# Moving the first group's scores into the fourth batch's feed-forward

## The chip, the cores and the metric

The kernel runs on one core of a Trainium2 chip. The metric is the device time of the whole program in microseconds, as a median of several runs of each kernel. The profile is of one separate execution, with a time of its own.

## The reference

The input x has 4 batches of 512 rows and 128 features. The block is a feed-forward, an attention and the same feed-forward again, each on a layer-normalised input and added to x (the feed-forwards by half):

```
x = x + 0.5 * ffn(layernorm(x), W1, b1, W2, b2, scale)
x = x + attn(layernorm(x), w_attn, b_attn, w_proj, b_proj)
x = x + 0.5 * ffn(layernorm(x), W1, b1, W2, b2, scale)
```

The feed-forward goes from 128 to 512 features and back, with a GELU between. Both of its weights get a correction for each batch, made of outer products of rows 1 to 16 of the normalised batch, times scale. The attention has 16 heads of 8 features, is causal over the 512 rows of a batch, and takes a softmax of scores scaled by the root of 8.

## The kernel before, in words

Five engines run lists of their own, which wait for each other by semaphores. The order of every list is written out by hand; nothing is planned at run time. B = 4 is the number of batches; a batch is four tiles of 128 rows.

**First feed-forward and QKV.** In stage s = 0 to 3 PE runs up(0, s) (line 789: four matmul chunks into the PSUM banks 3 to 6, each followed on ACT by a GELU, line 668), then down(0, s) (line 800: four parts in bank 7). Beside this stand the transposes of the normalised rows (line 776) and the matmuls q, k and v (lines 826, 834, 838) of the batch before. DVE makes the corrected weights two batches ahead (up_weights and down_weights), adds the residual, takes the statistics of the second layer norm, waits for POOL's power (rstd_of) and writes the normalised rows xn. ACT copies the transposed rows and evacuates q and k twice each (qk, line 671): once in float32 and once in bfloat16.

**Splitting.** q and k are each split into three bfloat16 parts, so that bfloat16 matmuls over 48 rows (six products of eight features) give float32 scores. split_q and split_k (line 356) have three steps: subtract, cast, subtract. DVE splits q of batch 0; POOL splits all the others. SP writes the parts to DRAM (line 416) and reads them back one quad of heads at a time, with the heads arranged by partition (load_quad, line 430). A semaphore qk_in per quad says that its rows have landed.

**Attention.** There are 16 groups: four batches of four quads. For a group the scores are computed twice. First PE computes them in ten chunks (s_tile, line 866) into a ring of four PSUM banks (banks 0 to 3), and DVE takes the row maxima of each chunk (maxima, line 1159), after which the bank is free. POOL splits the maxima into bfloat16 parts (split_max), PE transposes them ("M"), ACT copies them (max_rows) and SP loads them as three further rows beside q (load_max). Then PE computes the scores again, transposed and with the maxima subtracted (line 890, in banks 4 to 6), ACT takes the exponentials (line 709), POOL masks the diagonals (line 594), and PE multiplies with v (pv, line 924, in bank 7). This runs as a pipeline: in the step of one group PE issues the scores of that group between the second scores of the group two back and the v products of the group three back. The order within a step is in the lists EVEN, ODD and LAST.

**Around the change.** In the stage of batch 3 PE runs up, three parts of down, two score chunks of group 0, the last part of down, and then the QKV of batches 1 (v only), 2 and 3 with the other eight chunks between. The scores of group 1 follow, and before group 2 PE waits for all evacuations of q and k (qk_evac) and all of v (v_ok), as the banks 4 to 7 held them. On DVE, split_q of batch 0 stands at the end of stage 1, behind the weights of batch 3 and xn of batch 1. The first two chunks of maxima stand ahead of the residual of batch 3, the others behind xn of batch 3, with the v rows of batches 2 and 3 between. POOL splits q and k of batch 1 after xn of batch 3. ACT evacuates q and k of batch 3 before it copies the maxima of group 0.

**Last feed-forward.** It follows the attention, with the same functions and f = 1, and is bound by PE's matmuls.

Of the kernel before, what the change touches and what calls it, by code (L numbers as in the profile page):

```python
# [23 lines left out]
ACT = mybir.ActivationFunctionType  # L24
# [13 lines left out]
def macaron_program(nc, x, w_attn, b_attn, w_proj, b_proj, W1, b1, W2, b2, scale, out):  # L38
# [19 lines left out]
    with ExitStack() as ctx:  # L58
# [91 lines left out]
        q_ps, k_ps, v_ps = (([PS[:, n, :]] * (B - 2) + [PS[:, m, :]] * 2) for n, m in ((2, 4), (1, 5), (2, 6)))  # L150
        tq_ps = [PS[:, 0, :]] * (B - 2) + [PS[:, 3, :], PS[:, 7, :]]
# [226 lines left out]

        def tiles(t, b):
            return t[:, bass.ds(b * NT, NT), :]  # L380
# [105 lines left out]
        def _(pool):  # L486
# [72 lines left out]
            pool.wait_ge(ln_done, ln(1, B - 1) + 1)  # L559
            split_k(pool, 1)  # L560
            split_q(pool, 1)
# [35 lines left out]
            pool.wait_ge(v_ok, B)  # L597
            pool.wait_ge(vst_set, 3)
# [11 lines left out]
            split_q(pool, B - 2)  # L610
            late = iter([(split_k, 0), (split_k, 1), (split_k, 2), (split_q, 0), (split_q, 1), (split_q, 2)])
            for n, (b, j) in enumerate(((0, 2), (0, 3), (1, 0), (1, 1), (1, 2))):
                split_max(*back(b, j, 1))
                stage_v(*back(b, j, 2))
# [27 lines left out]
        def _(act):  # L642
# [20 lines left out]
            def gelu(g):  # L663

                need(act, ffn2_done, g - 1)
                for i in range(HB):
                    act.wait_ge(h_done, HB * g + i + 1)
                    act.activation(hT[:, g % 2, i, :], h_ps[:, i, :], ACT.Gelu, bias=b_cols[:, i:i + 1]  # L668
# [14 lines left out]

            transposed_weight(0, w1T, w1_ps)
            x_for_ffn(0, 0)
            transposed_weight(1, w2T, w2_ps)
            x_for_ffn(0, 1)
            transposed_weight(2, b_cols, b_ps)

            act.wait_ge(wT_ok, 3)  # L690
            for s in range(B + 1):
                if s < B:
                    gelu(s)
                if s + 2 < B:
                    x_for_ffn(0, s + 2)
                if s == 1:

                    act.wait_ge(b_ok, 2)
                if s >= 1:
                    x_transposed(ln(1, s - 1), tq_ps[s - 1], xT_qkv[:, :], v_done, s - 1)  # L700
                    qk(s - 1)
# [10 lines left out]
            def max_rows(b, j):  # L712
# [5 lines left out]
                act.activation(nmaxT[:, j % 2, :], bank[0:12, 0:T], ACT.Copy).then_inc(mT_ok, 1)  # L718

# [19 lines left out]
            over_batches(act, attention)  # L739
# [17 lines left out]
        def _(pe):  # L757
# [19 lines left out]
            def transposes(kind, b):  # L777
# [3 lines left out]
                if (kind, b) == (2, 0):  # L781

                    pe.wait_ge(s_max, S_CHUNKS * NQ)
                bank = tq_ps[b] if kind == 1 else t_ps[kind // 2]
# [4 lines left out]
            def up(f, b):  # L789
# [36 lines left out]
            def q(b):  # L826
# [3 lines left out]
                if b < B - 2:  # L830
                    need(pe, v_ok, b)
# [443 lines left out]
```

## Time and profile before

| | us |
|---|---|
| median of 3 runs (234.26 to 234.66) | 234.36 |
| the profiled execution | 234.53 |
| its span | 232.8 |
| PE busy | 203.7 (87%) |
| DVE busy | 194.2 (83%) |
| ACT busy | 143.3 (62%) |
| POOL busy | 106.0 (46%) |
| maxima on DVE, L1159, 256 instructions | 116.0 |

The span runs from the first to the last instruction of the profile; 1.7 us of the execution lie around it. The busy shares are means over stages with different limits: PE is busy in the two feed-forwards, DVE in the attention. The busy time of a matmul covers its pipeline, so neighbouring matmuls overlap. In a timeline, each row has the start, the busy time, the engine, the line, the operation with its operands, and how many alike were merged; in brackets stands how long the engine was idle before, and on what.

### The profile page before, as it was taken

What the parts mean: (1) busy time and instruction counts of PE and PEld (TensorE: products, weight loads), DVE (VectorE), ACT (ScalarE), POOL (GpSimd) and SP (SyncE); (2) the same over time, 40 slices, a digit from 0 to 9 for tenths busy, and PEclk for the clock granted to TensorE, in tenths of its full rate; (3) what the DMA queues carried; (4) which work ended last, traced back from release to release, by engine and by line L of the source; (5) the groups of instructions that cost most, each with busy time, mean ns of one, the idle gap of its engine ahead of it and who ended that gap; (6) DMA issues with size and microseconds to landing.
All of it is one profiled execution on the core that took longest, in us unless ns stands there. A gap on an engine that the chain in (4) does not pass through costs nothing.

```text
span 232.8 us, 5961 instructions
## 1 busy us (share of the span) xinstructions
PE 203.7 (87%) x1734; PEld 106.4 (46%) x1734; DVE 194.2 (83%) x776; ACT 143.3 (62%) x255; POOL 106.0 (46%) x211
## 2 busy tenths in 40 slices
PE   0597999988956998998899999999998999999993
PEld 0457668465412332433343433434334344479663
DVE  4889969708799989999999999999999998837611
ACT  2262463624136877887769778688887796840540
POOL 3534314102948758777644355246442686403000
PEclk9999999999975579999999999999999999999999
DMA  6653200754344502551211122022200023202411
GB/s 186 165 180 94 93 0 0 244 161 139 131 143 150 185 13 69 178 189 53 71 54 44 43 69 70 2 69 68 70 2 2 1 91 109 79 3 47 137 45 45
DMA packets 21055, 20.33 MB, mean 87 GB/s; under 512 B 2086, under 2 KB 19884, under 8 KB 21036
## 3 DMA queue, kind: packets, MB, share of 16 engines
q1 hardware_dynamic: 20208, 19.57, 26.8%
q10 hardware_dynamic: 828, 0.53, 0.8%
q8 instruction: 9, 0.15, 0.3%
q14 instruction: 10, 0.08, 0.1%
HBM read 12.52 MB, written 7.37 MB: 85 GB/s over the span
## 4 chain that ended last, share of the span: by engine, by line
PE 57%; DVE 20%; issue 8%; DMA 5%; POOL 4%; SPq 2%; ACT 2%; DVEq 0%; POOLq 0%; ACTq 0%
PE PS L924 13%; PE PS L866 11%; DVE PS L1159 10%; PE PS L820 10%; PE PS L798 7%; PE PS L890 6%; DVE nmax L1159 4%; DMA x_sb<-in_L_attn_x 2%; PE PS L949 2%; PE PS L786 2%; PE PS L908 2%; DVE xn L1067 1%; DMA k_rows<-kp 1%; PE PS L845 1%; SPq L416 1%
## 5 line engine op out<-in xcount | busy, mean ns | idle before, releaser
L1159 DVE CUSTOM_DVE_ANT_0 PS<-PS,causal 128x512 f32<-128x512 f32 (+3 forms) x256 | 116.0, 529 | 9.6 <-PE PS L866 9.4
L709 ACT ACTIVATE PT<-PS 128x512 f32<-128x512 f32 x160 | 86.5, 597 | 19.3 <-PE PS L890 18.0
L866 PE MATMUL PS<-kb,qb 48*128 48x512 bf16 (+3 forms) x256 | 56.0, 323 | 6.8 <-DVE nmax L1159 3.9
L594 POOL TENSOR_SCALAR_AFFINE_SELECT PT<-PT 128x512 f32<-128x512 f32 x64 | 39.5, 639 | 44.3 <-ACT PT L709 44.0
L890 PE MATMUL PS<-qb,kb 51*128 51x128 bf16 (+3 forms) x256 | 54.5, 315 | 1.4 <-DMA qb<-nmaxT 1.1
L924 PE MATMUL PS<-PT,v_st 128*32 128x256 f32 (+2 forms) x640 | 51.2, 397 | 2.1 <-ACT yT_raw L723 1.7
L866 PEld LDWEIGHTS PS<-kb,qb 48*128 48x128 bf16 x256 | 18.8, 97 | 44.2 <-DVE nmax L1159 28.1
L1159 DVE DVE_READ_ACCUMULATOR2_ANT nmax<- 128x1 f32 x256 | 36.3, 142 | 0.0
L507 POOL TENSOR_TENSOR rstd<-var_eps,mhalf 128x4 f32<-128x4 f32 x12 | 12.4, 1035 | 46.8 <-DVE var_eps L1057 46.7
L820 PEld LDWEIGHTS PS<-w2e,hT 128*128 128x128 f32 x256 | 30.0, 192 | 2.0 <-issue 1.8
L820 PE MATMUL PS<-w2e,hT 128*128 128x128 f32 x256 | 30.6, 275 | 0.0
L798 PE MATMUL PS<-xT,w1e 128*128 128x512 f32 x64 | 29.0, 596 | 0.0
L668 ACT ACTIVATE hT<-PS,b_cols 128x512 f32<-128x512 f32 x32 | 20.9, 692 | 8.5 <-PE PS L798 7.9
L890 PEld LDWEIGHTS PS<-qb,kb 51*128 51x128 bf16 x256 | 17.9, 96 | 9.8 <-issue 2.9
L924 PEld LDWEIGHTS PS<-PT,v_st 128*32 128x32 f32 x640 | 13.1, 108 | 20.2 <-issue 14.1
L1067 DVE TENSOR_SCALAR xn<-x_sb,mv,rstd 128x128 f32<-128x128 f32 x48 | 17.7, 442 | 3.5 <-POOL rstd L507 3.4
L798 PEld LDWEIGHTS PS<-xT,w1e 128*128 128x128 f32 x64 | 11.7, 190 | 12.6 <-issue 12.2
L657 ACT ACTIVATE xT<-PS 128x512 f32<-128x512 f32 x8 | 4.8, 602 | 16.6 <-PE PS L786 16.6
L1118 DVE SCALAR_TENSOR_TENSOR x_sb<-PS,x_sb 128x512 f32<-128x512 f32 x8 | 5.5, 687 | 10.5 <-PE PS L820 10.5
L1104 DVE SCALAR_TENSOR_TENSOR w2e<-even_bc,odd_s,w2T 128x128 f32<-128x128 f32 x32 | 12.8, 462 | 0.0
L1050 DVE BATCH_NORM_STATS2 stats<-x_sb 128x6 f32<-128x128 f32 x48 | 10.4, 280 | 2.5 <-DMA x_sb<-in_L_attn_x 2.3
L718 ACT ACTIVATE nmaxT<-PS 12x512 bf16<-12x512 bf16 x16 | 9.4, 585 | 5.1 <-PE PS L908 4.8
(92 smaller groups left out, 194.7 us busy)
## 6 DMA issues: line engine op xcount, KB each, us to landing
even_bc<-even_rows SPq DMA_DIRECT2D x8, 512.0 KB, 3.6
qb<-q_rows SPq DMA_DIRECT2D x32, 96.0 KB, 2.3
kb<-k_rows SPq DMA_DIRECT2D x32, 96.0 KB, 2.4
q_rows<-qp SPq DMA_DIRECT2D x4, 384.0 KB, 2.6
k_rows<-kp SPq DMA_DIRECT2D x4, 384.0 KB, 3.0
x_sb<-in_L_attn_x SPq DMA_DIRECT2D x4, 256.0 KB, 5.7
q_rows<-qp SPq DMA_DIRECT2D x4, 256.0 KB, 2.9
k_rows<-kp SPq DMA_DIRECT2D x4, 256.0 KB, 3.1
```

Of the source, the lines that this page charges most:

```text
L507: pool.tensor_tensor(rstd[:, n % 2, :], var_eps[:, n % 2, :], mhalf[:, :], ALU.pow).then_inc(ln_rstd, 1)
L594: pool.affine_select(out=part, in_=part, compare_op=ALU.is_ge, fill=0.0, base=0, pattern=[[0, 4], [1, P]], channel_multiplier=-1).then_inc ...
L668: act.activation(hT[:, g % 2, i, :], h_ps[:, i, :], ACT.Gelu, bias=b_cols[:, i:i + 1]).then_inc(gelu_done, 1)
L709: act.activation(PT[:, j % 2, c * 512:(c + 1) * 512], e_bank(j, c), ACT.Exp).then_inc(exp_done, 1)
L798: pe.matmul(h_ps[:, i, :], w1e[:, g % 2, i * P:(i + 1) * P], xT[:, g % 2, :]).then_inc(h_done, 1)
L820: last = pe.matmul(bank[:, t * P:(t + 1) * P], hT[:, g % 2, i, t * P:(t + 1) * P], w2e[:, g % 2, i * P:(i + 1) * P], start=(f == 1 and i = ...
L866: return pe.matmul(dst, rows_of(qb, hh, j, ROWS)[:, i * P:w], rows_of(kb, hh, j, ROWS)[:, 0:w])
L890: return pe.matmul(e_bank(j2, c)[:, off:off + w], rows_of(kb, hh, j2, ROWS + 3)[:, kblk * P:(kblk + 1) * P], rows_of(qb, hh, j2, ROWS + 3) ...
L924: last = pe.matmul(y_ps[32 * hh:32 * hh + 32, lo:hi], v_st[:, j % 2, kblk, hh, :], PT[:, j % 2, off + lo:off + hi], start=(n == 0 and j % ...
L1067: last = dve.tensor_scalar(xn[:, b, i, :], src[:, b * NT + i, :], mv[:, n % 2, i, 0:1], rstd[:, n % 2, i:i + 1], ALU.subtract, ALU.mult)
L1104: last = dve.scalar_tensor_tensor(out=rows(w2e[:, g % 2, :]), in0=e[:, i, :].rearrange("p (q r) -> p r q", r=4), scalar=odd_s[:, g % 2, 4 ...
L1159: return dve.tensor_tensor_reduce(out=src, in0=src, in1=causal[:, T - src.shape[1]:T], scale=-1.0, scalar=-NEG, op0=ALU.add, op1=ALU.min, ...
```

## The change

PE's list in the stage of batch 3 now has the chunks of group 0 from the end of up on, between the parts of down and the QKV of batch 2. v of batch 1 moves ahead of the last up chunk. The QKV of batch 3 moves into the steps of group 1 (transposes, q, k) and group 2 (v). Between the score chunks of these two groups PE issues pairs of matmuls whose result nobody reads (`warm`: a 128 by 128 identity times itself, 512 columns wide, in bfloat16). The PSUM banks are dealt out anew so that banks 0 to 3 are free for the ring: the fourth up chunk of batch 3 goes to bank 4 behind the first GELU, and q, k, v and the transposed rows of batches 2 and 3 use banks 4 to 7. DVE's, POOL's and ACT's lists follow. On DVE split_q of batch 0 moves ahead of the weights of batch 3. POOL splits q and k of batch 1 after xn of batch 2 and waits for the last v rows later. ACT copies the maxima of group 0 ahead of the QKV of batch 3. DVE adds the last v rows within group 2. In the diff, the functions exps and max_rows on ACT, which only move up, are left out.

```diff
--- before.py
+++ after.py
@@ -147,8 +147,9 @@
         b_ps = PS[:, 2, 0:HB + 2]
         even_ps = PS[:, 1, :].rearrange("p (k c) -> p k c", c=C)
 
-        q_ps, k_ps, v_ps = (([PS[:, n, :]] * (B - 2) + [PS[:, m, :]] * 2) for n, m in ((2, 4), (1, 5), (2, 6)))
-        tq_ps = [PS[:, 0, :]] * (B - 2) + [PS[:, 3, :], PS[:, 7, :]]
+        q_ps, k_ps, v_ps = (([PS[:, n, :]] * (B - 2) + [PS[:, m, :]] * 2) for n, m in ((2, 6), (1, 4), (2, 5)))
+        k_ps[B - 1], v_ps[B - 1] = PS[:, 5, :], PS[:, 7, :]
+        tq_ps = [PS[:, 0, :]] * (B - 2) + [PS[:, 5, :], PS[:, 7, :]]
         ring_ps = PS[:, 0:4, :]
         e_ps = PS[:, 4:7, :]
         y_ps = PS[:, 7, :]
@@ -376,6 +377,16 @@
         def split_k(eng, b, steps=range(3)):
             split(eng, b, kf, kp, kr, k_split, 4, steps)
 
+        def h_bank(g, i):
+
+            return PS[:, (4, 5, 6, 4)[i], :] if g == B - 1 else h_ps[:, i, :]
+
+        def h_before(g, i):
+
+            if g != B - 1:
+                return HB * (g - 1) + i + 1
+            return HB * g + 1 if i == HB - 1 else HB * (g - 1) + i + 2
+
         def tiles(t, b):
             return t[:, bass.ds(b * NT, NT), :]
 
@@ -556,9 +567,10 @@
                         pool.memset(v_st[:, n, :, :, 16 * n + HD], 1.0).then_inc(vst_set, 1)
                 if s == 1:
                     split_k(pool, 0)
-            pool.wait_ge(ln_done, ln(1, B - 1) + 1)
-            split_k(pool, 1)
-            split_q(pool, 1)
+                if s == B - 2:
+                    pool.wait_ge(ln_done, ln(1, s) + 1)
+                    split_k(pool, 1)
+                    split_q(pool, 1)
 
             def split_max(b, j):
 
@@ -594,8 +606,6 @@
                     pool.affine_select(out=part, in_=part, compare_op=ALU.is_ge, fill=0.0, base=0,
                                        pattern=[[0, 4], [1, P]], channel_multiplier=-1).then_inc(p_masked, 1)
 
-            pool.wait_ge(v_ok, B)
-            pool.wait_ge(vst_set, 3)
 
             def attention(b, steps=range(QUADS)):
                 for j in steps:
@@ -608,9 +618,13 @@
             split_max(0, 0)
             split_k(pool, B - 2)
             split_q(pool, B - 2)
+            pool.wait_ge(v_ok, B - 1)
+            pool.wait_ge(vst_set, 3)
             late = iter([(split_k, 0), (split_k, 1), (split_k, 2), (split_q, 0), (split_q, 1), (split_q, 2)])
             for n, (b, j) in enumerate(((0, 2), (0, 3), (1, 0), (1, 1), (1, 2))):
                 split_max(*back(b, j, 1))
+                if n == 1:
+                    pool.wait_ge(v_ok, B)
                 stage_v(*back(b, j, 2))
                 for half in range(2):
                     mask_p(*back(b, j, 2), [0] if half == 0 else [1, 2, 3])
@@ -665,7 +679,7 @@
                 need(act, ffn2_done, g - 1)
                 for i in range(HB):
                     act.wait_ge(h_done, HB * g + i + 1)
-                    act.activation(hT[:, g % 2, i, :], h_ps[:, i, :], ACT.Gelu, bias=b_cols[:, i:i + 1]
+                    act.activation(hT[:, g % 2, i, :], h_bank(g, i), ACT.Gelu, bias=b_cols[:, i:i + 1]
                                    ).then_inc(gelu_done, 1)
 
             def qk(b):
...
@@ -696,26 +727,11 @@
                 if s == 1:
 
                     act.wait_ge(b_ok, 2)
+                if s == B:
+                    max_rows(0, 0)
                 if s >= 1:
                     x_transposed(ln(1, s - 1), tq_ps[s - 1], xT_qkv[:, :], v_done, s - 1)
...
@@ -736,7 +752,9 @@
                                 step(at[0])
                         elif at and not (step is y_out and at[1] % 2 == 0):
                             step(*at, *args)
-            over_batches(act, attention)
+            attention(0, [2, 3])
+            with act.Fori(1, B) as b:
+                attention(b)
 
 
             attention(B, [0])
@@ -781,21 +799,24 @@
                 if (kind, b) == (2, 0):
 
                     pe.wait_ge(s_max, S_CHUNKS * NQ)
+                if (kind, b) == (1, B - 2):
+
+                    pe.wait_ge(gelu_done, HB * (B - 1) + 2)
                 bank = tq_ps[b] if kind == 1 else t_ps[kind // 2]
                 for i in range(NT):
                     last = pe.transpose(bank[:, i * P:(i + 1) * P], xn[:, b, i, :], ident[:, :])
                 last.then_inc(t_done, 1)
 
-            def up(f, b):
+            def up(f, b, parts=range(HB)):
                 g = B * f + b
                 pe.wait_ge(xT_ok, ln(2 * f, b) + 1)
                 if f == 1 and b == 0:
 
                     pe.wait_ge(exp_done, E_CHUNKS * NQ)
-                for i in range(HB):
-                    need(pe, gelu_done, HB * (g - 1) + i + 1)
+                for i in parts:
+                    need(pe, gelu_done, h_before(g, i))
                     pe.wait_ge(w1_ok, HB * g + i + 1)
-                    pe.matmul(h_ps[:, i, :], w1e[:, g % 2, i * P:(i + 1) * P], xT[:, g % 2, :]).then_inc(h_done, 1)
+                    pe.matmul(h_bank(g, i), w1e[:, g % 2, i * P:(i + 1) * P], xT[:, g % 2, :]).then_inc(h_done, 1)
 
             def down(f, b, parts=range(HB)):
 
@@ -829,10 +850,16 @@
                 need(pe, qk_evac, 4 * (b - 1) + 2)
                 if b < B - 2:
                     need(pe, v_ok, b)
+                elif b == B - 2:
+                    pe.wait_ge(gelu_done, HB * (B - 1) + 3)
                 pe.matmul(q_ps[b], wqk_by_dim[:, 0:C], xT_qkv[:, :]).then_inc(qk_done, 1)
 
             def k(b):
                 need(pe, qk_evac, 4 * b)
+                if b == B - 2:
+                    pe.wait_ge(gelu_done, HB * B)
+                elif b == B - 1:
+                    pe.wait_ge(v_ok, b)
                 pe.matmul(k_ps[b], wqk_by_dim[:, C:2 * C], xT_qkv[:, :]).then_inc(qk_done, 1)
 
             def v(b):
@@ -952,13 +979,25 @@
             PARTS = {"V": pv, "M": max_transposes, "Y": y_transposes,
                      "YT": proj_transposes, "PROJ": proj}
 
-            def attention(b, steps=range(QUADS)):
+            def warm(bank, v_last=False):
+
+                if bank == 4:
+                    pe.wait_ge(qk_evac, 4 * (B - 1))
+                else:
+                    pe.wait_ge(xT_ok, ln(1, B - 1) + 1)
+                    pe.wait_ge(v_ok, B if v_last else B - 1)
+                for n in range(2):
+                    pe.matmul(PS[:, bank, :], ident_b[:, :], view(ident_b[:, :], [[0, NT], [1, P]]))
+
+            def attention(b, steps=range(QUADS), between={}):
                 for j in steps:
                     for what in STEPS[j]:
                         at, part = back(b, j, later(what)), what.rstrip("0123456789")
                         if part == "S":
                             if at or back(b, j, 2):
                                 scores(at, back(b, j, 2), int(what[1:]))
+                            if (j, what) in between:
+                                between[j, what]()
                             continue
                         if at is None:
                             continue
@@ -983,31 +1022,39 @@
                     k(s - 1)
 
 
-            up(0, B - 1)
-            down(0, B - 1, (0, 1, 2))
+            up(0, B - 1, (0, 1, 2))
+            v(B - 3)
+            up(0, B - 1, (3,))
+            scores((0, 0), None, 0)
             pe.wait_ge(qk_evac, 4 * (B - 2))
-            scores((0, 0), None, 0)
             scores((0, 0), None, 1)
+            down(0, B - 1, (0,))
+            pe.wait_ge(v_ok, B - 2)
+            scores((0, 0), None, 2)
+            down(0, B - 1, (1,))
+            scores((0, 0), None, 3)
+            down(0, B - 1, (2,))
+            scores((0, 0), None, 4)
+            scores((0, 0), None, 5)
             down(0, B - 1, (3,))
-            v(B - 3)
+            scores((0, 0), None, 6)
             transposes(1, B - 2)
             q(B - 2)
+            scores((0, 0), None, 7)
             k(B - 2)
-            pe.wait_ge(v_ok, B - 2)
-            scores((0, 0), None, 2)
-            scores((0, 0), None, 3)
+            scores((0, 0), None, 8)
             v(B - 2)
-            scores((0, 0), None, 4)
-            transposes(1, B - 1)
-            for c in range(5, S_CHUNKS):
-                scores((0, 0), None, c)
-                if c in (5, 6, 7):
-                    {5: q, 6: k, 7: v}[c](B - 1)
-            attention(0, [1])
-
+            scores((0, 0), None, 9)
+            attention(0, [1], {(1, "S0"): lambda: warm(4), (1, "S1"): lambda: warm(4), (1, "S2"): lambda: warm(4),
+                               (1, "S3"): lambda: warm(4), (1, "S4"): lambda: transposes(1, B - 1),
+                               (1, "S5"): lambda: warm(4), (1, "S6"): lambda: q(B - 1), (1, "S7"): lambda: warm(4),
+                               (1, "S8"): lambda: k(B - 1), (1, "S9"): lambda: warm(4)})
+
+            pe.wait_ge(qk_evac, 4 * B)
+            attention(0, [2], {(2, "S0"): lambda: warm(7), (2, "S1"): lambda: v(B - 1),
+                               (2, "S7"): lambda: warm(7, True), (2, "S9"): lambda: warm(7, True)})
             pe.wait_ge(v_ok, B)
-            pe.wait_ge(qk_evac, 4 * B)
-            attention(0, [2, 3])
+            attention(0, [3])
             with pe.Fori(1, B) as b:
                 attention(b)
 
@@ -1200,30 +1247,33 @@
 
             for s in range(B):
                 if s == B - 1:
-
-                    maxima(0, 0, 0)
-                    maxima(0, 0, 1)
+                    v_rows(s - 2)
+                    for c in range(6):
+                        maxima(0, 0, c)
                 residual(0, s, x_sb, x1_sb)
                 dve.wait_ge(ffn_res, s + 1)
                 ln_statistics(1, s, x1_sb)
+                if s == 1:
+                    split_q(dve, 0)
                 if s + 2 < B:
                     up_weights(0, s + 2)
                 if s == B - 1:
-                    v_rows(s - 2)
+                    for c in (6, 7):
+                        maxima(0, 0, c)
                 normalised(1, s, x1_sb)
                 if s + 2 < B:
                     down_weights(0, s + 2)
                 if s == 1:
-                    split_q(dve, 0)
-                if 0 < s < B - 1:
-                    if s < B - 2:
-                        v_rows(s - 1)
-            for c in range(2, S_CHUNKS):
-                if c == 5:
-                    v_rows(B - 2)
-                maxima(0, 0, c)
-            v_rows(B - 1)
-            attention(0, [1, 2, 3])
+                    v_rows(0)
+            maxima(0, 0, 8)
+            v_rows(B - 2)
+            maxima(0, 0, 9)
+            attention(0, [1])
+            for c in range(S_CHUNKS):
+                if c == 3:
+                    v_rows(B - 1)
+                maxima(0, 2, c)
+            attention(0, [3])
             with dve.Fori(1, B) as b:
                 attention(b)
```

## Rows read from the trace of the kernel before

**Rows 1.** The table of stages: start:end, length, busy time of each engine, clock, DMA.

```profile
46.40:66.41 20.01, 16.35 (x95) 9.97 (x93) 12.33 (x49) 5.38 (x9) 6.82 (x7) 1.00 0.50 157
...
66.41:73.67 7.26, 4.29 (x20) 1.35 (x22) 7.25 (x34) 4.15 (x6) 6.36 (x10) 0.56 0.18 62
...
96.47:190.00 93.53, 86.82 (x962) 35.56 (x958) 91.52 (x402) 74.93 (x142) 49.86 (x115) 1.00 0.19 57
```

**Rows 2.** The timeline of DVE.

```profile
33.72 1.14 DVE L1094 SCALAR_TENSOR_TENSOR w1e<-even_bc,odd_s,w1T 128x128 f32<-128x128 f32 x4
...
34.77 3.45 DVE L1067 TENSOR_SCALAR xn<-x_sb,mv,rstd 128x128 f32<-128x128 f32 x4
...
39.56 0.69 DVE L364 TENSOR_TENSOR qr<-qf,qp 128x512 f32<-128x512 f32 x1
...
45.28 1.12 DVE L1067 TENSOR_SCALAR xn<-x_sb,mv,rstd 128x128 f32<-128x128 f32 x4 [1.12 <-POOL rstd L507]
...
51.97 0.70 DVE L1159 CUSTOM_DVE_ANT_0 PS<-PS,causal 128x512 f32<-128x512 f32 x1 [5.57 <-PE PS L866]
...
65.81 0.69 DVE L1124 TENSOR_TENSOR v_all<-PS,bv_bc 128x512 f32<-128x512 f32 x1
...
75.69 0.73 DVE L1159 CUSTOM_DVE_ANT_0 PS<-PS,causal 128x512 f32<-128x512 f32 x1
...
84.37 0.57 DVE L1159 CUSTOM_DVE_ANT_0 PS<-PS,causal 128x384 f32<-128x384 f32 x1 [0.71 <-PE PS L866]
...
197.81 3.11 DVE L1094 SCALAR_TENSOR_TENSOR w1e<-even_bc,odd_s,w1T 128x128 f32<-128x128 f32 x4
```

**Rows 3.** The chain of waits: start, length, what.

```profile
44.41 3.08 DMA k_rows<-kp
...
48.89 2.53 DMA kb<-k_rows
```

**Rows 4.** The timeline of PE.

```profile
42.18 1.10 PE L832 MATMUL PS<-xT_qkv,wqk_by_dim 128*128 128x512 f32 x2 [0.51 <-DVE v_all L1124]
...
43.97 3.60 PE L798 MATMUL PS<-xT,w1e 128*128 128x512 f32 x8
...
47.63 2.84 PE L820 MATMUL PS<-w2e,hT 128*128 128x128 f32 x24
...
51.56 0.39 PE L866 MATMUL PS<-kb,qb 48*128 48x512 bf16 x2 [1.09 <-DMA kb<-k_rows]
...
51.88 1.16 PE L820 MATMUL PS<-w2e,hT 128*128 128x128 f32 x8
...
52.87 1.06 PE L845 MATMUL PS<-wattn,xT_qkv 128*128 128x128 f32 x8
...
55.05 1.12 PE L832 MATMUL PS<-xT_qkv,wqk_by_dim 128*128 128x512 f32 x2 [0.69 <-ACT xT_qkv L657]
```

**Rows 5.** The table of stages for PE alone: busy, then clock, DMA.

```profile
65.00:66.00 1.00, 0.00 (x0) 1.00 1.01 343
...
67.00:68.00 1.00, 0.65 (x2) 0.61 0.10 35
...
76.00:78.00 2.00, 2.00 (x20) 0.50 0.88 304
...
84.00:85.00 1.00, 1.00 (x16) 0.86 0.00 0
```

**Rows 6.** The timeline of SP's queue.

```profile
43.10 2.24 SPq L416 DMA_DIRECT2D k_rows<-kp  x3
```

**Rows 7.** The timeline of POOL.

```profile
34.80 1.16 POOL L364 TENSOR_TENSOR kr<-kf,kp 128x512 f32<-128x512 f32 x1 [0.17 <-ACT kp L681]
...
36.73 1.16 POOL L370 TENSOR_TENSOR kp<-kr,kp 128x512 bf16<-128x512 f32 x1
...
196.43 3.82 POOL L512 TENSOR_TENSOR x_sb<-x_sb,b_bc 128x512 f32<-128x512 f32 x3
```

**Rows 8.** The timeline of ACT.

```profile
67.67 0.69 ACT L680 ACTIVATE qf<-PS,bqs 128x512 f32<-128x512 f32 x1 [7.68 <-DMA q_rows<-qp]
```

More of the change, by code:

```diff
@@ L682, in qk @@
                                    ).then_inc(qk_evac, 1)
[L684 to L701, printed above, removed]
             def exps(b, j, chunks):
@@ L718, in max_rows @@
                 act.activation(nmaxT[:, j % 2, :], bank[0:12, 0:T], ACT.Copy).then_inc(mT_ok, 1)
+            transposed_weight(0, w1T, w1_ps)
+            x_for_ffn(0, 0)
+            transposed_weight(1, w2T, w2_ps)
+            x_for_ffn(0, 1)
+            transposed_weight(2, b_cols, b_ps)
+            act.wait_ge(wT_ok, 3)
+            for s in range(B + 1):
+                if s < B:
+                    gelu(s)
+                if s + 2 < B:
+                    x_for_ffn(0, s + 2)
+                if s == 1:
+                    act.wait_ge(b_ok, 2)
+                if s == B:
+                    max_rows(0, 0)
+                if s >= 1:
+                    x_transposed(ln(1, s - 1), tq_ps[s - 1], xT_qkv[:, :], v_done, s - 1)
+                    qk(s - 1)
             def y_out(b, j):
@@ L1208, in _ @@
                 ln_statistics(1, s, x1_sb)
+                if s == 1:
+                    split_q(dve, 0)
                 if s + 2 < B:
```

## The prediction, made before the changed kernel was run

> **What bounds the kernel now.** I read the page first (busy shares, the clock line), then a table of stages, then the timeline of each engine around the change, last the chain of waits for what gates the first scores. The table of stages is cut where DVE begins a group of score maxima. A group costs DVE some 7.25 us (66.41 to 73.67: 7.25 busy of 7.26), and from 96.47 to 190 DVE is busy 91.52 of 93.53 us [rows 1]. So from the second group on the kernel runs at DVE's pace: whatever moves DVE's start of that group moves the end. Before it, from 46.40 to 66.41, DVE is busy only 12.33 of 20.01 us [rows 1]: 7.7 us idle. 5.57 us of that is one wait, from the normalisation of batch 2 (ends 46.3) to the first maxima at 51.97 [rows 2]; the rest is small waits between chunks of the first group, among the QKV of batches 2 and 3. PE could not give the first scores earlier for two reasons: the quad's k rows landed only at 51.42 [rows 3], and three parts of the fourth down projection stand ahead of them [rows 4].
>
> A second loss is PE's clock: full at 66, 0.61 in 67 to 68 after an idle microsecond at 65, half at 76 to 78, and back at 84 to 85 [rows 5]. DVE feels it as one wait of 0.71 before 84.37 [rows 2].
>
> **The change, part by part.** Terms are of the profiled execution, 234.53 us: the span of 232.8 and 1.7 around it, 0.17 above the median of 234.36.
>
> *Loads.* split_q of batch 0 on DVE started at 39.56 [rows 2], behind the weights of batch 3 and xn of batch 1, and SP wrote q, then k (first k issue 43.10 [rows 6]), the last k write being issued at 44.41 and landing at 47.48 [rows 3]; the k load landed at 51.42, 3.9 later. Now split_q follows the statistics, where odd_s and the four w1e began: w1e at 33.72 [rows 2], odd_s an estimated 0.2 ahead of it, so about 33.5. Its three operations need 1.9. POOL's split of k runs from 34.80 and its last operation starts at 36.73 and takes 1.16 [rows 7], so k is ready at 37.9 and q is out before it. Three k issues take 1.3 to the last start (43.10 to 44.41), the landing 3.1, the load 3.9: 37.9 + 1.3 + 3.1 + 3.9 = 46.2. Bounds: 51.4 if nothing is won, 46.0 if writes land a little sooner. PE asks for it at 48.3, so 2 us of slack hide this end.
>
> *DVE beside POOL.* xn of batch 1 took 3.45 beside POOL's split of k [rows 2, 7], against 1.12 for the same four at 45.28 [rows 2]; w1e took 3.11 (197.81) beside POOL's additions at 196.43 [rows 2, 7]. One DVE operation gets through per POOL operation. The order changes which DVE operations are caught (the last of split_q and two operations of the weights instead of three of xn; the POOL power at 33.6 left w1e at 1.14 [rows 2]), not how long: about 2.3 us both ways. xn of batch 1 then ends near 40.1, and PE wants it at 40.2; the v rows still end near 42.0 and PE's q(1) at 42.18, which waited 0.51 for them [rows 4], stays. Bounds: 0.5 better (w1e not held), 0.75 worse (none gets through). I take 0.
>
> *PE in the fourth feed-forward.* up starts at 43.97 and its eight passes take 3.60 with the tail of the last [rows 4], so 0.86 a chunk. Three chunks to 46.55, v(1) 0.9 (1.06 with its tail [rows 4]) to 47.45, fourth chunk to 48.3; it waits for the first GELU (46.3; ACT begins them after the evacuation of batch 1), which is earlier. Scores 0 and 1: two matmuls in 0.39 [rows 4], to 48.7. Down part 0 with its bias matmul 1.17 to 49.9, S2 to 50.1, part 1 (0.95: 24 matmuls in 2.84 [rows 4]) to 51.0, S3 51.2, part 2 52.15, S4 and S5 (0.3 each with the extra tile) 52.75, part 3 53.7. In the old order the eight of part 3 began at 51.88 and ended at 52.95 [rows 4]: 0.75 later now. Then S6, transposes of batch 2, the 0.69 gap for ACT's copy [rows 4], q, S7, k, S8, v, S9 to about 58.95.
>
> *DVE in the same stretch.* 0.65 per 512-wide chunk, 0.77 per 384+128, 0.77 per 256 pair. S0 at 48.6, six chunks to 54.0 with gaps of 1.8 in all, residual and statistics to 56.0, S6 and S7 while POOL makes rstd, xn to 58.7, S8 59.5, v rows of batch 2 60.1 (0.6 each, 65.81 to 66.41 [rows 2]), S9 60.9. Before, the second group could begin at 66.41; now at 60.9: 5.5 earlier, of which 0.6 is the v rows of batch 3, which come back in group 2.
>
> *Second group: new PE work in line.* PE waits until 61.0 for the ring bank that S9's maxima free, then issues in order S2 to S9, five pairs of unread matmuls (0.4 a pair, taken from the score pair's 0.39; 0.8 at half clock), the max transposes, the transposes of batch 3 (0.45), q and k (0.95 each): 0.2 + 0.2 + 4x0.3 + 2x0.25 + 5x0.4 + 0.5 + 0.45 + 1.9 = 7.0, to 68.0, against DVE's 7.25. PE's order, not its sum, makes DVE wait: S7 stands behind q (0.25) and S9 behind k (0.33). Behind k, ACT evacuates two copies (0.69 in the row [rows 8], the next starting 0.1 before the end) from 67.6 to 68.75, and PE's third group waits for them (qk_evac): S0 is readable at 69.2, DVE free at 68.65: 0.53. In group 2 the pair after S0 and v(3) (0.9) after S1 make DVE wait 0.15 + 0.65. Sum 1.9; from below 0 if PE runs ahead of the ring, from above 3.5 if ACT's copies and v each cost their full length. ACT takes the max rows of group 0 before the copies of batch 3, so the bias-of-max load goes out at 63.5 and lands before 67; the old 7.68 wait of ACT for a q write [rows 8] is gone, as those writes go out at 51 to 54. POOL's splits of batch 1 move to 46.4 to 52.6, where POOL idled, and its splits of batch 2 still end with the group. SP's list is the same.
>
> *Sum.* The thirteen chunks from 66.41 to the S3 of group 2 at 75.69 [rows 1, 2] took 9.3. Now 60.9 + 9.3 + 0.6 (v rows) + 1.9 = 72.7: 3.0 earlier. With the clock full, the 0.71 before 84.37 goes: 3.7. What follows is DVE's pace, unchanged. 234.36 - 3.7 = **230.6 us**.
>
> **The clock, weighed.** PE was busy for all of 76 to 78 at half clock, with both kinds of score matmul, and it rose only at 84 to 85, after the value matmuls had begun [rows 5]. The Trainium skill (TensorE: Matmul & The Clock Gate, What's actually happening) says that the half clock is the default and that a busy PE is what releases it. By that rule the crowded second group and all behind it keep the full clock, 230.6. The row differs from it, as PE was busy there and the clock stayed at half, so the first rival below, 231.3, keeps a chance.
>
> **Rivals.**
> 1. *The clock falls in group 2*, where after v(3) only scores run until the pair behind S7. For: 76 to 78 [rows 5]. Against: it starts from full clock, with q, k and v shortly before. Group 2 itself does not suffer (before, at half clock, DVE's first wait on PE of weight in it and after it is the 0.71 of 84.37 [rows 2]), but that 0.7 stays: 231.3.
> 2. *PE's extra work hides in the ring*: the 1.9 is 0: 228.7. For: 7.0 of PE against 7.25 of DVE. Against: q, k and the wait for the evacuation stand in line just where four banks are used up.
> 3. *The loads do not come earlier* (the writes wait on something not seen): scores at 51.5 instead of 48.3 shift everything by 3.2 less small gaps: 233.7. Against: POOL's k parts were ready at 37.9 while the write came at 43.10.
> 4. *Slower: the clock falls in the second group's start*, when PE waits for S9's maxima (59.8 to 61.0). The 6.4 us of PE work from 61.0 to the end of k become 12.8, S0 of group 2 is readable at 75.6 against 73.67, pair and v(3) cost another 2.3 and the v rows 0.6: 239. If the clock comes back on the way, the loss shrinks; it decides the sign once more than 4 us of that work run at half. For: the drop at 67 came after an idle stretch [rows 5]. Against: that one held a whole microsecond with no matmul at all (65 to 66) and little on either side; here unread matmuls fill half of it.
>
> **How the numbers follow.** Forecast 0.55 (its own range 229.4 to 231.4), rival 1 0.16, rival 2 0.14, rival 3 0.06, rival 4 0.09. For 8 in 10: from 228.6 (most of rival 2) to 232.2 (rival 1, with DVE's port at its worst of 0.75). 0.2%, 0.47 us, is what a measurement tells from no change. Faster: all but rival 4, less a little of rival 3: 0.90. Same 0.03, slower 0.07 (a part of rival 4 ends faster).
>
> **What would show it.** k load of quad 0 landed near 46; DVE's first maxima at 48.6, group 1's first at 60.9, S3 of group 2 at 72.7; waits of DVE on PE of about 2 us in groups 1 and 2 and none of 0.7 in group 3; granted clock 1.00 throughout 58 to 90. Wrong if the first maxima come after 50, if group 1 lasts over 9.5 us on DVE, or if the clock column shows 0.5 before 70.

## The result: 234.4 to 231.9 us

The changed kernel takes 231.91 us in the median (231.68 to 232.01) against 234.42 for the kernel before on the same chip; the ratio of the two is 0.9896, with a 95% interval of 0.988 to 0.9912. That is 2.5 us faster, where 3.7 were forecast: inside the range of 228.6 to 232.2, close to its upper end. The profiled execution has a span of 230.1 us, against 232.8. Every ratio is of the runs that are not over 1.5% above the fastest of their kernel, while medians and ranges are of all runs.

Groups are counted from one here: the second group is group 1 of the prediction. S0 to S9 are the ten score chunks of a group. The table of stages of the changed kernel, cut as in [rows 1] where DVE begins a group of maxima (start:end, length, busy time of PE, weight loads, DVE, ACT and POOL, clock, DMA):

```profile
61.07:70.65 9.58, 8.99 (x40) 2.85 (x40) 7.88 (x35) 4.28 (x7) 7.01 (x12) 1.00 0.39 132
70.65:79.22 8.57, 7.15 (x60) 2.77 (x58) 7.92 (x34) 7.61 (x14) 4.79 (x9) 1.00 0.23 76
79.22:86.40 7.18, 6.28 (x73) 2.22 (x76) 7.18 (x35) 5.72 (x11) 5.03 (x11) 1.00 0.11 33
86.40:93.90 7.50, 6.73 (x85) 2.39 (x78) 7.40 (x35) 6.54 (x13) 5.25 (x12) 1.00 0.40 131
93.90:187.40 93.50, 86.82 (x959) 35.53 (x958) 91.49 (x401) 74.91 (x142) 49.68 (x115) 1.00 0.18 54
```

The second group's maxima begin at 61.07 instead of 66.41 [rows 1]: 5.34 us earlier. The clock column is 1.00 throughout. But the second group now lasts 9.58 us on DVE instead of 7.26 [rows 1], 2.32 longer, and the third 8.57 instead of 7.25 (73.67, the end of the second in [rows 1], to 80.92 in the trace of before), of which 0.6 is the moved v rows. The fourth group is 0.82 shorter (7.18 against 8.00), since the 0.71 wait of [rows 2] is gone. The rest is nearly the same: the last row lasts 93.50, that of before 93.53 [rows 1]. -5.34 + 2.32 + 1.32 - 0.82 is -2.52; the small rest comes with the fifth group and the tail.

What the second group waits for, in DVE's timeline of the changed kernel (start, busy, engine, line, operation, and in brackets the idle time before it with the engine that ended it; CUSTOM_DVE_ANT_0 takes the maxima of a chunk):

```profile
48.54 0.70 DVE L1206 CUSTOM_DVE_ANT_0 PS<-PS,causal 128x512 f32<-128x512 f32 x1 [0.49 <-PE PS L893]
...
66.88 0.57 DVE L1206 CUSTOM_DVE_ANT_0 PS<-PS,causal 128x384 f32<-128x384 f32 x1 [0.50 <-PE PS L893]
...
69.12 0.43 DVE L1206 CUSTOM_DVE_ANT_0 PS<-PS,causal 128x256 f32<-128x256 f32 x1 [0.50 <-PE PS L893]
...
70.65 0.70 DVE L1206 CUSTOM_DVE_ANT_0 PS<-PS,causal 128x512 f32<-128x512 f32 x1 [0.66 <-POOL nmax_r L583]
...
72.81 0.70 DVE L1206 CUSTOM_DVE_ANT_0 PS<-PS,causal 128x512 f32<-128x512 f32 x1 [0.65 <-PE PS L893]
...
74.03 0.69 DVE L1206 CUSTOM_DVE_ANT_0 PS<-PS,causal 128x512 f32<-128x512 f32 x1
```

All the long waits are on PE. The one at 70.65 carries POOL's name, but the POOL result that this instruction waits for was ready at 62.3; PE's chunk, begun at 70.12, is what came last. The three waits that end at 66.88, 69.12 and 70.65 are 1.66 of the 2.32 us. Nearly all of the rest is busy time: DVE is busy for 7.88 us in the second group instead of 7.25. A 512-wide chunk takes 0.65 from start to start where the next is ready (61.07 to 61.72), but 0.76 where the next comes late (70.65 to 71.41). The chunk at 70.12 stood behind this (PE's timeline, the same columns, in the changed kernel):

```profile
61.28 0.39 PE L893 MATMUL PS<-kb,qb 48*128 48x512 bf16 x1
61.60 0.61 PE L990 MATMUL PS<-ident_b 128*128 128x512 bf16 x2
62.13 0.39 PE L893 MATMUL PS<-kb,qb 48*128 48x512 bf16 x1
62.45 0.61 PE L990 MATMUL PS<-ident_b 128*128 128x512 bf16 x2
62.99 0.39 PE L935 MATMUL PS<-ident_b,nmax_p 128*12 128x128 bf16 x4
...
67.31 0.39 PE L893 MATMUL PS<-kb,qb 48*128 48x256 bf16 x2
67.63 1.12 PE L863 MATMUL PS<-xT_qkv,wqk_by_dim 128*128 128x512 f32 x2
68.69 0.39 PE L893 MATMUL PS<-kb,qb 48*128 48x256 bf16 x2
...
70.12 0.39 PE L893 MATMUL PS<-kb,qb 48*128 48x512 bf16 x1 [0.50 <-ACT kp L695]
```

From 61.28 to 69.62 PE does not pause. L990 is the unread matmuls: a pair holds the list for 0.53 (61.60 to 62.13). A lone score chunk between other matmuls holds it for 0.32 (61.28 to 61.60). The chunk behind k (L863) starts at 68.69, ACT's two copies of k end at 70.06, and only then may the third group start.

### The profile page after: what moved, and what is told of

Read it like the earlier page. It is cut to its first block, busy times and chain, and to the rows that moved or that the text cites. A ratio compares the mean times of both kernels' runs of the same rounds, so it can differ in the third digit from the quotient of the medians.

```text
span 230.1 us, 6004 instructions
## 1 busy us (share of the span) xinstructions
PE 205.6 (89%) x1754; PEld 106.5 (46%) x1754; DVE 194.6 (85%) x776; ACT 144.1 (63%) x255; POOL 106.3 (46%) x211
## 4 chain that ended last, share of the span: by engine, by line
PE 64%; DVE 19%; issue 6%; ACT 4%; POOL 4%; DMA 2%; DVEq 0%; SPq 0%; POOLq 0%; ACTq 0%
PE PS L951 13%; PE PS L893 11%; PE PS L841 11%; PE PS L819 10%; DVE PS L1206 8%; PE PS L917 5%; DVE nmax L1206 3%; PE PS L807 2%; DMA x_sb<-in_L_attn_x 2%; PE PS L976 2%; POOL PT L606 2%; PE PS L935 2%; PE PS L855 1%; DVE xn L1114 1%; PE PS L863 1%
## 5 line engine op out<-in xcount | busy, mean ns | idle before, releaser
L893 PE MATMUL PS<-kb,qb 48*128 48x512 bf16 (+3 forms) x256 | 54.2, 301 | 4.9 <-DVE nmax L1206 3.4
L917 PE MATMUL PS<-qb,kb 51*128 51x128 bf16 (+3 forms) x256 | 52.7, 301 | 0.3 <-ACT PT L704 0.2
L951 PE MATMUL PS<-PT,v_st 128*32 128x256 f32 (+2 forms) x640 | 50.3, 390 | 2.0 <-ACT yT_raw L739 1.7
L893 PEld LDWEIGHTS PS<-kb,qb 48*128 48x128 bf16 x256 | 18.1, 94 | 44.3 <-DVE nmax L1206 28.0
L1206 DVE DVE_READ_ACCUMULATOR2_ANT nmax<- 128x1 f32 x256 | 37.0, 144 | 0.0
L841 PE MATMUL PS<-w2e,hT 128*128 128x128 f32 x256 | 31.2, 276 | 0.0
L917 PEld LDWEIGHTS PS<-qb,kb 51*128 51x128 bf16 x256 | 17.4, 94 | 7.1 <-issue 2.5
L1114 DVE TENSOR_SCALAR xn<-x_sb,mv,rstd 128x128 f32<-128x128 f32 x48 | 15.4, 393 | 3.0 <-POOL rstd L518 2.8
L1097 DVE BATCH_NORM_STATS2 stats<-x_sb 128x6 f32<-128x128 f32 x48 | 10.4, 280 | 2.2 <-DMA x_sb<-in_L_attn_x 2.0
```

What stands on the lines that cost most here:

```text
L841: last = pe.matmul(bank[:, t * P:(t + 1) * P], hT[:, g % 2, i, t * P:(t + 1) * P], w2e[:, g % 2, i * P:(i + 1) * P], start=(f == 1 and i = ...
L893: return pe.matmul(dst, rows_of(qb, hh, j, ROWS)[:, i * P:w], rows_of(kb, hh, j, ROWS)[:, 0:w])
L917: return pe.matmul(e_bank(j2, c)[:, off:off + w], rows_of(kb, hh, j2, ROWS + 3)[:, kblk * P:(kblk + 1) * P], rows_of(qb, hh, j2, ROWS + 3) ...
L951: last = pe.matmul(y_ps[32 * hh:32 * hh + 32, lo:hi], v_st[:, j % 2, kblk, hh, :], PT[:, j % 2, off + lo:off + hi], start=(n == 0 and j % ...
L1114: last = dve.tensor_scalar(xn[:, b, i, :], src[:, b * NT + i, :], mv[:, n % 2, i, 0:1], rstd[:, n % 2, i:i + 1], ALU.subtract, ALU.mult)
L1206: return dve.tensor_tensor_reduce(out=src, in0=src, in1=causal[:, T - src.shape[1]:T], scale=-1.0, scalar=-NEG, op0=ALU.add, op1=ALU.min, ...
```

## The experiments

All are compared with the kernel before on the same chip; "the changed kernel" is the one of the result.

**Without the unread matmuls of the second group.**

```diff
-            attention(0, [1], {(1, "S0"): lambda: warm(4), ... (1, "S9"): lambda: warm(4)})
+            attention(0, [1], {(1, "S4"): lambda: transposes(1, B - 1),
+                               (1, "S6"): lambda: q(B - 1), (1, "S8"): lambda: k(B - 1)})
```

> The changed kernel without the seven pairs of unread matmuls in the second group's step (the three pairs in the third group's stay). Theory A (the pairs stand in line: each takes 0.54 us of PE's list, and four of them stand between the maxima that PE waits for at 61.3 and the end of k of batch 3, so they push the third group back by 4 x 0.54 = 2.2 us): the second group lasts 7.3 to 7.7 us on DVE instead of 9.58, the clock stays at 1.00, 229.8 to 230.2 us. Rival B (the pairs hold the clock): without them the granted clock falls to 0.5 before 72, PE's q, k and chunks double from 5.5 to 11 us, the second group lasts over 10 us and the time is 233 to 235 us.

Measured: 234.66 us in the median (231.73 to 235.21), ratio 0.9962 (0.992 to 1.0003) where the changed kernel has 0.9896: most of the gain is lost. The nine times go with the mean granted clock of their run: 231.73 at 0.993, 232.7 to 232.9 at 0.982 to 0.984, 234.7 to 235.2 at 0.968 to 0.971. Its table of stages for PE alone (busy, then clock, DMA) is of a profiled execution of 234.91 us:

```profile
60.00:62.00 2.00, 0.72 (x5) 1.00 0.00 0
62.00:64.00 2.00, 1.39 (x11) 1.00 0.02 4
64.00:66.00 2.00, 1.86 (x9) 0.53 0.02 7
66.00:68.00 2.00, 2.00 (x7) 0.50 0.63 216
```

The clock falls to half at 64, after PE was busy 0.72 and 1.39 of 2 us, and q, k and the chunks then run at half speed: the second group lasts 10.4 us and the third 10.35, at clocks of 0.63 and 0.72. DVE waits for PE 1.12, 0.91 and 1.78 us where the changed kernel has 0.50, 0.50 and 0.65. Rival B holds in the profile, and the clocks of the other runs fit it. In line the pairs cost time; without them, in this order, the clock costs more.

**Without any unread matmul.** The three pairs of the third group's step are left out as well.

> The changed kernel without any of the ten pairs of unread matmuls. Theory A: as without those of the second group, and the wait of DVE behind the pair after S0 of the third group goes too: 229.5 to 230.0 us, clock 1.00. Rival B: the clock falls in the second or third group and stays at half until the value matmuls have run for some us; a fall in the third group alone costs the 0.7 us of a wait in the fourth (230.3 to 230.8), a fall in the second group 233 to 236 us.

Measured: 235.58 (232.55 to 236.82), ratio 1.002 (0.9981 to 1.006). Without its unread matmuls the change is worth nothing: all that the early scores win is given back. In the profile, of an execution of 235.96 us, the clock falls at 64, comes back for 74.5 to 78, and falls again for 78 to 88: rival B.

**Without those of the third group only.**

> The changed kernel without the three pairs of unread matmuls of the third group's step (the seven of the second group's stay). Theory A (the pair after S0 stands in line ahead of S1 and v, 0.54 us, the others are covered): 231.3 to 231.5 us if the clock stays. Theory B (they hold the clock behind v): it falls in the third group, after v, and the fourth group gets the 0.7 us wait of the kernel before: 232.0 to 232.7 us. Rival: 231.9, the pairs neither cost nor help.

Measured: 233.25 (232.18 to 233.95), ratio 0.995 (0.9928 to 0.9973). Theory B, at more than its price. The table for PE alone, then DVE's timeline, both of this kernel (an execution of 232.67 us):

```profile
72.00:74.00 2.00, 1.36 (x16) 1.00 0.04 8
74.00:76.00 2.00, 1.32 (x16) 1.00 0.01 3
76.00:78.00 2.00, 1.54 (x10) 0.58 0.30 88
78.00:80.00 2.00, 1.98 (x16) 0.50 0.40 112
```

```profile
81.99 0.57 DVE L1205 CUSTOM_DVE_ANT_0 PS<-PS,causal 128x384 f32<-128x384 f32 x1 [0.71 <-PE PS L893]
```

The third group starts at 70.62 as in the changed kernel and gains 0.67 by S2 (72.14 instead of 72.81), as theory A had it; then the clock falls at 76, behind scores and the transposes of the maxima alone, and the 0.71 wait of the kernel before is back, with 0.28 and 0.41 more behind it. So, in this order of PE's list, the pairs of both groups earn more than they cost.

**Half and twice as many in the second group.** One or four matmuls at each of the seven places instead of two; the edit of the first is shown, and the other has 4 for the 1.

```diff
-                for n in range(2):
+                for n in range(1 if bank == 4 else 2):
```

> The changed kernel with one unread matmul instead of two at each of the seven places of the second group's step. Theory A (a matmul in line costs its own time while the clock is full: 0.22 us for each one more, four of them ahead of the end of k): k's evacuation ends 0.9 us earlier, DVE's third group starts at 69.8 instead of 70.65: 231.0 to 231.2 us, if the clock stays at 1.00. Theory B (half as many do not hold the clock): it falls near 64 to 66 as without any, 233 to 235 us, or two clusters of times.

> The changed kernel with four unread matmuls instead of two at each of the seven places of the second group's step. Theory A (they stand in line ahead of q and k): four places ahead of the end of k, 2 x 0.22 us more each, 1.7 us in all: the third group starts on DVE at 72.4, 233.5 to 233.8 us, clock 1.00. Rival (they run in time in which PE waits anyway, the shortfall against the forecast has another cause): 231.8 to 232.2 us.

With four: 234.51 (234.26 to 234.68), 2.6 us more than the changed kernel, at a clock of 1.00. PE's timeline of it:

```profile
62.35 0.39 PE L893 MATMUL PS<-kb,qb 48*128 48x512 bf16 x1
62.67 1.04 PE L990 MATMUL PS<-ident_b 128*128 128x512 bf16 x4
63.64 0.39 PE L893 MATMUL PS<-kb,qb 48*128 48x512 bf16 x1
```

Four hold the list for 0.97 instead of 0.53: 0.22 for each matmul, as expected. Nearly all of the 2.6 us lies in the second group, which lasts 11.99 us instead of 9.58, and four places of 0.44 make only 1.76 of these 2.41. With twice as many, those after S0 and S1 no longer fit into PE's wait either: S2 starts 0.90 after the group's first maxima (61.45) instead of 0.21 (61.28 after 61.07). That is 0.69 more. Theory A holds and its size was short: two places thought to be covered were not.

With one: 230.91 and 231.32 in two runs, 236.06 and 236.85 in the two others. The profile is of the 230.91: clock 1.00 from 56 to 86, and the second group lasts 8.81 us instead of 9.58. So each theory gets its share: where the clock holds, a matmul less at each place is worth about what theory A says; but it does not hold in every run. The runs of 236.06 and 236.85 had a mean granted clock of 0.97, those of 230.91 and 231.32 one of 1.00. Where in the span their clock fell is not shown, as no profile was taken of them.

**split_q of batch 0 back at its old place.**

> The changed kernel with split_q of batch 0 back at the end of DVE's stage 1, behind the weights of batch 3 and xn of batch 1. Theory A (the loads of the first quad gate the first scores unless split_q comes early): the k load lands at 51 to 51.5, the first scores run at 51.6 instead of 48.1, 3.2 to 3.5 us are lost: 235.0 to 235.5 us, slower than the kernel before. Rival (the order on PE is what gives the gain, the loads have slack): 231.9 us.

Measured: 238.97 (236.33 to 239.19), ratio 1.0159 (1.0084 to 1.0234). It is slower than the kernel before, in the median by more than expected. PE's timeline, and the table for PE alone:

```profile
50.93 0.61 PE L893 MATMUL PS<-kb,qb 48*128 48x512 bf16 x2 [3.03 <-DMA kb<-k_rows]
51.48 0.61 PE L838 MATMUL PS<-b_rows,ones_b 96*128 96x512 bf16 x1
51.88 1.91 PE L841 MATMUL PS<-w2e,hT 128*128 128x128 f32 x8
```

```profile
52.00:54.00 2.00, 2.00 (x10) 0.50 0.65 184
```

PE waits 3.03 us for the k load, as theory A said, and at the end of that wait its clock falls: a part of the down projection takes 1.91 instead of the 1.16 of the same eight in [rows 4]. The loads gate the first scores, and here a late load costs twice: once for the wait, once for the clock behind it. The three runs near 239 had a mean granted clock of 0.978, the one of 236.33 had 0.990.

**Only split_q moved, in the kernel before.**

> The kernel before with only split_q of batch 0 moved ahead of the weights of batch 3. Theory A (the loads land near 45.5, but the first two chunks stand behind three parts of the down projection, so only PE's wait of 1.09 us for them goes): 233.2 to 233.6 us. Rival (the early loads are all of the gain): 231.9 us. Rival (another wait takes its place): 234.4 us.

Measured: 233.62 (232.71 to 234.16), ratio 0.9964 (0.994 to 0.9988): 0.7 us of the gain comes by this line alone, as theory A said (its range ended at 233.6). SP's queue has the first load at 42.28 instead of 47.55, and PE takes the first scores as soon as its down parts let it (50.59, with no wait):

```profile
42.28 0.83 SPq L430 DMA_DIRECT2D qb<-q_rows  x2
```

```profile
50.59 0.39 PE L866 MATMUL PS<-kb,qb 48*128 48x512 bf16 x2
```

So neither part does it alone. By the medians, the move of split_q gives 0.7, the new order without it loses 4.7, and both together gain 2.5.

**QKV of batch 3 earlier, few or no unread matmuls.** If PE's list is what delays the second group, q, k and v of batch 3 belong where PE has slack, and the pairs fall away. The transposes go after S0, where PE waits for a bank anyway.

```diff
+            attention(0, [1], {(1, "S0"): lambda: transposes(1, B - 1), (1, "S2"): lambda: q(B - 1),
+                               (1, "S6"): lambda: k(B - 1), (1, "S9"): lambda: v(B - 1)})
+            attention(0, [2], {(2, "S5"): lambda: warm(7, True),
+                               (2, "S7"): lambda: warm(7, True), (2, "S9"): lambda: warm(7, True)})
...
-                    qk(s - 1)
+                    if s < B:
+                        qk(s - 1)
+                    else:
+                        qk(s - 1, (0,))
+                        max_rows(0, 0)
+                        qk(s - 1, (1,))
```

> QKV of batch 3 earlier in the second group's step (transposes after S0, q after S2, k after S6, v after S9), ACT's evacuations around the copy of the first maxima, and no unread matmul in that step (three pairs in the third, after S5, S7 and S9). Theory A (what delays DVE in the second and third group is PE's list: pairs, then q and k late, then the wait for k's evacuation, then v): PE needs 6.2 us for the step from 61.3, DVE 7.3; the second group lasts 7.3 to 7.7 us and the third 7.9: 229.0 to 229.6 us if the clock stays full. Theory B (without unread matmuls the clock falls, whatever else stands there): it falls near 64 to 68, 232 to 235 us.

> As the kernel with QKV of batch 3 early, with two pairs of unread matmuls in the second group's step, after S1 (where PE waits for a bank anyway) and after S4. Theory A: the pair after S1 costs at most 0.15 us, that after S4 is covered by the ring: 229.0 to 229.8 us, and the clock more surely at 1.00. Theory B (seven pairs are needed): the clock falls, 232 to 235 us.

Measured: 228.67 (228.48 to 228.80), ratio 0.9756 (0.9729 to 0.9782): 5.6 us faster than the kernel before and 3.2 faster than the changed one, a little below theory A's range. With two pairs in the second group's step: 228.95 (228.83 to 229.01), ratio 0.977 (0.9743 to 0.9797), not better, and the clock falls there too (0.50 at 72 to 74). The table of stages, with the columns of [rows 1], and the one for PE alone, of the kernel without pairs in the second group:

```profile
61.22:68.42 7.20, 6.62 (x36) 2.74 (x36) 7.20 (x33) 4.60 (x7) 6.47 (x10) 1.00 0.18 61
68.42:76.16 7.74, 6.73 (x48) 2.21 (x48) 7.74 (x34) 6.38 (x13) 4.95 (x12) 0.78 0.51 170
76.16:83.34 7.18, 6.28 (x73) 2.23 (x76) 7.18 (x33) 5.99 (x12) 5.43 (x12) 1.00 0.20 57
```

```profile
68.00:70.00 2.00, 0.94 (x7) 0.96 0.98 337
70.00:72.00 2.00, 2.00 (x14) 0.50 0.92 316
72.00:74.00 2.00, 2.00 (x15) 0.69 0.02 6
```

DVE is busy for the whole of the three groups (7.20 of 7.20, 7.74 of 7.74, 7.18 of 7.18): no wait is left. So theory A holds but for its condition: the clock falls all the same, from 70 to 73. It costs DVE nothing in these groups, since by then q, k and v are behind, and only scores, the transposes of the maxima and an unread pair stand in PE's list.

**The same without any unread matmul.**

> The kernel with QKV of batch 3 early, and no unread matmul anywhere. Theory A (with q, k and v in front, nothing that DVE waits for stands in PE's list while the clock is low): the second group still lasts 7.2 us on DVE; the clock falls near 69 and stays low for longer, which costs the wait of 0.7 that the kernel before had, and little else: 228.6 to 229.6 us. Theory B (the three pairs in the third group bring the clock back in time): the clock is at half into the fourth group and the time is 230 us or more.

Measured: 229.69 (229.33 to 230.92), ratio 0.9813 (0.9768 to 0.9858). The clock is at half from 72 to 79, and DVE waits 0.41 us on PE in the fourth group and 0.22 in the fifth; the rest of the 1.0 us lost has no one place. The result lies between the two theories: the clock is at half into the fourth group, which begins at 76.36, as theory B had it, but the time is nearer to theory A's. With QKV in the right place the three pairs are worth 1.0 us by the medians; with QKV late all ten are worth 3.7 (235.58 against 231.91).

## Why the prediction was right, and where it missed

The sign, the mechanism and the range held, and one term of the sum was too small: the 1.9 us for PE's work in the second and third group measured 3.1 (61.07 to 74.03 is 12.96, less 9.3 and the 0.6 of the v rows). That 231.91 still lies in the range is partly luck, as the upper end was made of rival 1 and DVE's port at its worst, and neither came. By its steps:

- **Loads: right.** k was out from 38.06 on SP (37.9 forecast), the first load issued at 41.82, the k load landed at 45.65 (46.2), and the first scores ran at 48.12 (48.3). That they gate the first scores once split_q is late is shown by the run with its old place (238.97).
- **DVE beside POOL: right in its sum.** xn of batch 1 ended at 39.7 (40.1), the v rows at 41.7 (42.0), and PE's q(1) waited 0.56 for them where [rows 4] had 0.51. The operations that POOL held up were odd_s and w1e; the last of split_q, which the prediction counted among them, kept its 0.69.
- **The fourth feed-forward and the first group: right.** First maxima at 48.54 (48.6), the second group at 61.07 (60.9).
- **Second group, PE's work in line: right mechanism, wrong size, and it is the miss.** Forecast 8.3 us from the first maxima to the third group's (60.9 to 69.2), measured 9.58. The prediction named a length over 9.5 here as a sign that it is wrong, and this step was. The stretch from S2 to the end of k was given 6.4 us and took 7.4. A pair of unread matmuls was priced at 0.4, as two score matmuls in one row of [rows 4]; it holds the list for 0.53. A lone 512-wide chunk was priced at 0.2, half of that row; it holds the list for 0.32. Four pairs (S2, S3, S5, S7) and the chunks of that stretch make 0.5 + 0.4, nearly all of the 1.0. The row could not give these prices, because its two matmuls run side by side: each uses 48 rows, in different halves of the 128. In the changed kernel two such matmuls also hold the list for 0.32 (48.12 to 48.44), no longer than one:

```profile
48.12 0.39 PE L893 MATMUL PS<-kb,qb 48*128 48x512 bf16 x2
48.44 0.39 PE L838 MATMUL PS<-b_rows,ones_b 96*128 96x512 bf16 x1
```

The unread matmuls use all 128 rows and run one behind the other, 0.32 for the first and 0.21 for the second; the run with four confirms 0.22 for each further one. Of the 1.2 us by which the gain is short of the forecast, this step makes 1.28 and the later start of the group 0.17; the third and fourth group give 0.2 back.

- **Third group: right.** 8.57 us, where 69.2 to 77.9 follows from the forecast; the waits at S1 and S2 were given 0.15 and 0.65, and these chunks came 0.10 and 0.76 late. That the idle time in front of S2 is 0.65 to the hundredth is luck: v was given 0.9 and held PE's list for 1.09 (71.30 to 72.39).
- **Clock: right.** 1.00 throughout, and 0.82 from the fourth group where 0.71 was counted. In the prediction the pairs were a cost, and an argument against rival 4. The runs without them show that in this order of PE's list nearly nothing of the gain is left without them.
- **Rivals.** Rival 2 did not happen, as PE's work did not hide. Rival 3 and rival 4 did not happen in the changed kernel either, and both are what happens when one part is taken out: late loads (238.97), and a clock that falls in the second group (234.66). Rival 1 is the kernel without the third group's pairs: its forecast 0.7 came back as 1.3.
- **The rule that was weighed.** In the changed kernel the clock is full through the second group, where PE is busy for 8.99 of 9.58 us. By the Trainium skill (TensorE: Matmul & The Clock Gate, What's actually happening) a busy PE is what releases the clock, and this part of the trace agrees. The row that differed stands too: in the kernel before, PE was busy with scores for 2.00 of 2 us at half clock at 76 to 78 [rows 5]. There the measurement decides. The run without the third group's pairs had its clock fall behind scores and the transposes of the maxima alone, and in the kernel with QKV early it rose at 72 to 74, behind an unread pair.

What stays open: how much of the 3.2 us of the early QKV is its order (with that of ACT's evacuations, which changed with it) and how much the pairs that fell away. The two runs with one matmul at each place and a full clock took 231.1 in the mean. Without the four of these, at 0.32 each, that counted in the changed kernel, a full clock would give an estimated 229.8. About 2.1 would then be the pairs and 1.1 the order. No run shows it, as the clock does not hold without them.

## What to carry to other kernels

Before an operation is moved between others, take its price from a row in which it stands as it will stand: here two score matmuls that ran side by side took 0.32, one alone took 0.32 as well, and two that cannot run side by side took 0.53. Everything behind it in PE's list pays that price. Work for other stages, and work that only keeps a clock up, belongs at the places where the engine waits anyway; put the long-latency ones (here q, k and their evacuation) first there, and ask after each move whether the filler is still needed. And where a wait is removed, check the clock behind the old wait and behind the new one: here a fall made DVE wait for up to 1.78 us at a time where q, k and v stood in PE's list, for up to 0.71 where scores and value products did, and not at all where only scores, the transposes of the maxima and unread matmuls did.

## What the runs showed of the hardware

- DVE and POOL hold each other up both ways, though not in every pair of operations. With split_q beside it, POOL's power took 1.53 us, where it takes 1.01 at 43.96, and its first subtraction 1.37 against 1.16 in [rows 7]. On DVE, odd_s took 1.13 us beside the subtraction, and the four w1e 2.52 beside the two that follow, against 1.14 in [rows 2]. Those two POOL operations kept their 0.61 and 1.16:

```profile
35.02 1.13 DVE L1134 TENSOR_SCALAR odd_s<-xT,scale_bc 128x8 f32<-128x8 f32 x1
36.19 2.52 DVE L1141 SCALAR_TENSOR_TENSOR w1e<-even_bc,odd_s,w1T 128x128 f32<-128x128 f32 x4
```

```profile
33.25 1.53 POOL L518 TENSOR_TENSOR rstd<-var_eps,mhalf 128x4 f32<-128x4 f32 x1 [6.03 <-DVE var_eps L1104]
34.76 1.37 POOL L365 TENSOR_TENSOR kr<-kf,kp 128x512 f32<-128x512 f32 x1
```

- Some of these kernels take different times in different runs of the same program, and the mean granted clock differs with them: 230.9 to 236.9 us with one unread matmul at each place (clock 1.00 to 0.97), 231.7 to 235.2 without those of the second group (0.993 to 0.968). The changed kernel and the one with QKV early stay within 0.4 us. One run of the former kind does not price an order.
